# Rounding Wv behind the second instead of the fourth unit of scores in an eight-core attention and phase-network layer

## The edit

The two roundings of Wv move in the order of the first segment from behind `q2` (behind the fourth unit of scores, `s3`) to directly behind the second unit of scores, `s1`, ahead of `elk-`. Nothing else is changed.

```diff
-    first = """s0 elq- t0- s1 elk- s2 t1- q0 st0 n- s3 z0 q1 q2 W4a W5d st1 z1 q3 a0 k0 k1 z2 lnsc k2 a1 lnsh k3 elq z3 af0
+    first = """s0 elq- t0- s1 W4a W5d elk- s2 t1- q0 st0 n- s3 z0 q1 q2 st1 z1 q3 a0 k0 k1 z2 lnsc k2 a1 lnsh k3 elq z3 af0
         v0- v1- elk v2- v3- t0 v0 af1 vg- L0 v1 v2 F0 t1 L1 av0 mu n av1 v3 x0 vg ldx"""
```

## What the kernel has to compute

```python
xn = _layernorm(x, axis=-1)
# attention, per segment of 256 rows
def step(carry, inp):
    mem, z = carry
    q_s, k_s, v_s = inp
    sq = jax.nn.elu(q_s) + 1.0
    att_mem = sq @ mem / (sq @ z)
    sk = jax.nn.elu(k_s) + 1.0
    mem = mem + jnp.einsum('bhlk,bhlv->bhkv', sk, v_s)
    z = z + sk.sum(axis=-2, keepdims=True).transpose(0, 1, 3, 2)
    att_dot = jax.nn.softmax(jnp.einsum('bhik,bhjk->bhij', q_s, k_s) * scale, axis=-1)
    att = att_dot @ v_s
    att = gate * att_mem + (1.0 - gate) * att
    return ((mem, z), att)
# network
real = jnp.einsum('bti,io->bto', x, jnp.cos(theta + theta_noise))
imag = jnp.einsum('bti,io->bto', x, jnp.sin(phi + phi_noise))
return jnp.sqrt(real * real + imag * imag)
# layer
x = x + attention(xn) @ Wo + network(xn)
```

## Where the time went without the edit

| what | value |
|---|---|
| time, three runs | 579.24, 578.66, 579.20 us; median 579.2 |
| profiled execution, its own time | 579.16 us |
| its span, slowest core (core 3) | 577.6 us |
| spans of cores 0 to 7 | 573.9, 576.7, 573.3, 577.6, 572.9, 576.4, 573.4, 575.7 us |
| granted TensorE clock, cores 0 to 7 | 0.976, 0.973, 0.979, 0.973, 0.979, 0.972, 0.976, 0.974 |
| TensorE busy, core 3, whole span | 538.8 us (93%) |
| VectorE, ScalarE busy | 376.4 us (65%), 360.4 us (62%) |
| core 3, 40 to 50 us | TensorE 5.67 busy, clock 0.56, DMA share 0.92 |
| core 3, 50 to 60 us | TensorE 10.00 busy, clock 1.00, DMA share 0.30 |
| core 3, 60 to 70 us | TensorE 7.82 busy, clock 1.00, DMA share 1.02 |
| core 3, 140 to 573 us | TensorE 431.77 busy of 433.00, clock 1.00 |

### Its profile

One profiled execution on the slowest core, in us unless ns is written; L12 is line 12 of the kernel. 1 busy time (PEld: TensorE's weight loads), 2 busy tenths in 40 slices (PEclk: granted clock), 3 DMA queues, 4 the chain that ended last, 5 costly groups with the idle time before them and its releaser, 6 DMA issues.

```text
span 577.6 us, 11146 instructions; the slowest of 8 cores (572.9 to 577.6 us)
## 1 busy us (share of the span) xinstructions
PE 538.8 (93%) x4090; PEld 296.2 (51%) x4090; DVE 376.4 (65%) x611; ACT 360.4 (62%) x534; POOL 20.2 (3%) x30
## 2 busy tenths in 40 slices
PE   5738767999999999999999999999999999999996
PEld 2426444645644646464555646464645555464342
DVE  3456665569565776767576767678676767555555
ACT  2536767587774757567474747575665747475664
POOL 1011122000000000000000000000000000000000
PEclk9878986999999999999999999999999999999999
DMA  8994999995249576657866565777676654755454
GB/s 222 316 325 91 265 274 249 251 266 114 37 169 233 147 121 228 126 202 146 219 127 190 125 151 196 122 240 113 202 146 219 132 162 92 195 81 107 139 127 157
DMA packets 127944, 101.42 MB, mean 176 GB/s; under 512 B 107794, under 2 KB 107795, under 8 KB 127892
## 3 DMA queue, kind: packets, MB, share of 16 engines
q1 hardware_dynamic: 123012, 82.89, 56.2%
q0 software_dynamic: 4880, 17.83, 13.2%
HBM read 58.76 MB, written 16.78 MB: 131 GB/s over the span
## 4 chain that ended last, share of the span: by engine, by line
PE 88%; ACT 5%; DVE 2%; DMA 2%; issue 2%; SPq 0%; ACTq 0%; DVEq 0%
PE pd L621 38%; PE pd L366 19%; PE pd L594 10%; PE pd L440 10%; PE pm L466 4%; PE pm L549 3%; DMA xr_sb<-wq 2%; ACT Pn L479 2%; DVE nm L473 1%; PE pm L516 1%; PE pm L494 1%; PE pmem L534 1%; ACT sin_b L304 1%; PE pm L353 0%; ACT skn L423 0%
## 5 line engine op out<-in xcount | busy, mean ns | idle before, releaser
L479 ACT ACTIVATE Pn<-pm,nm 128x256 bf16<-128x256 f32 x256 | 100.6, 479 | 36.0 <-DVE nm L473 35.6
L473 DVE TENSOR_REDUCE nm<-pm 128x4 f32<-128x1024 f32 x64 | 78.4, 1224 | 65.1 <-PE pm L466 65.0
L621 PE MATMUL pd<-sin_b,xnT 128*128 128x512 bf16 x512 | 120.3, 379 | 0.0
L621 PE MATMUL pd<-cos_b,xnT 128*128 128x512 bf16 x512 | 119.1, 380 | 0.0
L621 PEld LDWEIGHTS pd<-cos_b,xnT 128*128 128x128 bf16 x512 | 47.5, 98 | 54.5 <-issue 1.1
L621 PEld LDWEIGHTS pd<-sin_b,xnT 128*128 128x128 bf16 x512 | 47.0, 98 | 53.3 <-issue 3.0
L634 ACT ACTIVATE rr<-pd 128x1024 bf16<-128x1024 f32 x32 | 32.8, 1027 | 60.9 <-PE pd L621 60.9
L366 PE MATMUL pd<-xnT,wq_b 128*128 128x256 bf16 x512 | 62.0, 280 | 4.4 <-ACT wq_b L204 3.1
L594 PE MATMUL pd<-wo_b,aT 128*128 128x512 bf16 x256 | 62.5, 380 | 0.0
L440 PE MATMUL pd<-wv_b,xnT 128*128 128x512 bf16 x256 | 60.6, 387 | 0.0
L366 PE MATMUL pd<-xnT,wk_b 128*128 128x256 bf16 x512 | 59.5, 273 | 0.3 <-DVE gt L261 0.3
(11 more groups left out here) (103 smaller groups left out, 520.5 us busy)
## 6 DMA issues: line engine op xcount, KB each, us to landing
x_sb<-x SPq DMA_DIRECT2D x32, 512.0 KB, 8.0
xr_sb<-x SPq DMA_DIRECT2D x16, 1024.0 KB, 6.6
y<-xr_sb SPq DMA_DIRECT2D x31, 512.0 KB, 3.1
xr_sb<-wq SPq DMA_DIRECT2D x2, 1024.0 KB, 10.6
cos_b<-wk SPq DMA_DIRECT2D x2, 1024.0 KB, 16.3
sin_b<-wv SPq DMA_DIRECT2D x2, 1024.0 KB, 17.9
stg<-th POOLq DMA_DIRECT2D x2, 1024.0 KB, 11.3
stg<-thn POOLq DMA_DIRECT2D x2, 1024.0 KB, 12.0
```

The lines of the kernel that those rows point to most:

```text
L473: T["nm", a] = m0free[0] = dve.put(lambda e: e.reduce_max(nm[:, o:o + 4], M0[:, :].rearrange("p (g c) -> p g c", c=256), axis=AX.X, negate ...
L479: t = act.put(lambda e, h=h, g=2 * bank + sl: e.activation(Pn[u][:, 256 * h:256 * h + 256], M0[:, 256 * g:256 * g + 256], AF.Exp, bias=nm[ ...
L621: t = pe.put(lambda e, kt=kt: e.matmul(Dp[k][:, 512 * half:512 * half + 512], xt[:, 256 * kt + 128 * u:256 * kt + 128 * u + 128], w_b[:, 1 ...
```

## Measured

About level: a run takes 0.22% less time than it did.

The changed kernel takes 578.49 us (median of 20 runs) against 579.26 us before (median of 20). The ratio is 0.9978, with a 95% interval of 0.9970 to 0.9987: faster by about a fifth of a per cent. In a second measurement of both kernels on one chip, the ratio was 0.9989 (0.9978 to 0.9999).

A forecast was written before the change was run, and what follows sets the result against it. TensorE is busy nearly without a gap from about 140 us, so only a shorter start-up reaches the end. The sum was 579.2 - 2.0 - 0.3 + 0.1 = 577.0 us, range 574.6 to 579.0.

The forecast's parts named there:

- Both roundings fit into idle time: Start-up: ScalarE's 1.93 us rounding fits 2.18 us idle before the third exponentials, VectorE's 1.22 into 1.40 before the third maximum.
- The noise is issued some 10 us earlier: GpSimd's queue: piece 1's noise, before at 54.84 us, goes some 10 us earlier; ScalarE's 2.03 us wait for it goes.
- A cost of 0 to 0.3 us for the move: Start-up on ScalarE and VectorE: both moved roundings fit into idle time, so the move costs 0 to 0.3 us.
- +0.1 for this cost: Last term of the forecast sum, 579.2 - 2.0 - 0.3 + 0.1 = 577.0 us.
- a further -0.3 us: Third term of the forecast sum, 579.2 - 2.0 - 0.3 + 0.1 = 577.0 us.
- The slow cores gain about 2.0 us: First two sines: without ScalarE's wait and most of TensorE's 2.68 us idle, slow cores gain about 2.0 us, fast little.
- The clock can add or take one or two us: Clock, 0.62 to 0.81 by core between 82 and 100 us: can add or take one or two us.
- The strongest way to the other side, 580.5 us: Earlier phases compete with x's loads or roundings miss the third scores; TensorE's clock falls longer: about 580.5 us; slower 0.10.

## Review

### Why the prediction was right in its sign and too large in its size

**The main cause.** The change makes the kernel faster because ScalarE, on the cores that had this wait, no longer waits 1.5 to 2.0 us for the noise of the second phase piece (piece 1), the transfer that stood in GpSimd's queue behind a load that waited for Wv's rounding. Moving that one transfer ahead of the load, with the roundings where they were, gave the same: 578.80 us against 579.37, ratio 0.9982 (0.9972 to 0.9992). The gain is 0.8 us (579.26 to 578.49) and not the 2.2 us forecast because the time is that of the slowest of eight cores. In the profile before, the two cores whose TensorE clock returned late did not have the wait, and one of them, which had also started late, stood at 576.7 us right behind the slowest, at 577.6. In the mean the slowest core went from 577.87 to 576.74 and 577.08 us in two measurements of the changed kernel.

**Both roundings fit into idle time: right.** The third exponentials, for which they had to be done, start 7.50 us behind the first ones on core 3; before it was 7.51.

**The noise is issued some 10 us earlier: right.** It was 9.6 us (45.25 against 54.84 us on core 3), and none of the 32 cores waits for it in the four profiles in which it could go early (the changed kernel twice, the one with only ScalarE's rounding moved, the one with only the noise moved ahead). In the profile before, three of eight cores did.

**A cost of 0 to 0.3 us for the move: right, at its upper end, for a reason not named.** ScalarE's copy of the state's transpose starts 11.06 to 11.08 us behind the first exponentials on all 16 cores with ScalarE's rounding at the old place, and 11.35 to 11.38 on all 32 with it moved. Moving VectorE's rounding or leaving it made no difference. TensorE's transposes stand behind this copy, so the 0.3 us pass on. On the cores whose clock returned early, all of it is left at ScalarE's table load for the first sines (25.85 to 25.87 us behind the first exponentials against 25.56 to 25.58). On the late ones about half is left: two late cores on which the clock fell 1.39 us ahead of the first exponentials took 27.37 us to this point with the rounding moved and 27.22 without. The slowest core of each profile with the wait gone was a late one, so the change pays 0.15 us there rather than 0.3. The sum itself had +0.1 for this cost, and a further -0.3 us for which the prediction gives no reason.

**The slow cores gain about 2.0 us: this is the mis-sized term.** The slowest core gained 0.8. The step treated the slow cores (1, 3, 5 and 7) as one kind. They were two. First core 3 and then core 1, both before, with ScalarE's table load and the first two sines:

```profile
62.50 1.28 ACT L304 ACT_TABLE_LOAD   x1
63.80 2.00 ACT L304 ACTIVATE cos_b<-stg,cb 128x2048 bf16<-128x2048 f32 x1
67.83 2.00 ACT L304 ACTIVATE cos_b<-stg,cb 128x2048 bf16<-128x2048 f32 x1 [2.03 <-DMA stg<-thn]
```

```profile
65.53 1.28 ACT L304 ACT_TABLE_LOAD   x1
66.82 4.04 ACT L304 ACTIVATE cos_b<-stg,cb 128x2048 bf16<-128x2048 f32 x2
```

Core 1 reaches this point 3 us later; by then the noise has landed, and it has next to nothing to gain. In the changed kernel core 1 has the table load at 65.53 us again, and its two sines take 3.90 us instead of 4.04. From the table load to the end of the span every core without a wait takes 510.9 to 512.5 us, in every profile. A core with the wait takes 513.5 to 515.5. So each span is a sum: the start of the first exponentials, from there to the table load 25.6 or 25.9 us (clock back early) or 27.2 to 27.8 (late), then 511 to 512, plus what the wait costs.

On the core that has it the wait costs more than its own length. Core 3 before lost 3.9 us against core 1 behind the table load (515.1 against 511.2), with a wait of 2.03. By the starts of the same VectorE instructions, core 3 was 3.0 us ahead of core 1 before the sines, 1.0 ahead at 71 us (the wait), 0.4 ahead at 85 us and 0.9 behind at 102 us. The 1.9 us behind the wait are lost around a stretch at the low clock, which lasted from 82.9 to 96.6 us on core 3 and from 85.1 to 91.9 us on core 1. The stretch from 92 to 98 us, core 3 first, then core 1, both before (the third number from the end is the granted clock):

```profile
92.00:98.00 6.00, 4.73 (x46) 2.39 (x43) 3.35 (x6) 5.29 (x4) 1.27 (x2) 0.62 1.05 205
```

```profile
92.00:98.00 6.00, 4.74 (x74) 3.06 (x75) 4.03 (x9) 5.49 (x5) 1.49 (x2) 1.00 1.06 198
```

Between 92 and 98 us the granted clock is 0.62 on the core that waited and 1.00 on the one that did not. So the three waiting cores had 2.2 to 3.9 us to gain (514.1 to 515.1 against 511.2 to 511.9 on cores without a wait), less the 0.3, and the late ones next to nothing. With the stream held back until late cores waited too, the kernel took 581.85 us, 3.1 us over the changed kernel measured beside it: that is what the wait costs when the slowest core has it.

**The clock can add or take one or two us: right, but it is luck and not the change.** The clock falls to 0.50 at 33 to 39 us, ahead of all that the change moves. When it returns goes with how far ahead of the first exponentials it fell: on all 26 cores with 1.52 us or more it came back 46.6 to 49.5 us into the span, on all 22 with 1.49 us or less between 50.6 and 56.2 us. This holds with ScalarE's rounding at the old place (16 cores, 5 of them late) and at the new one (32 cores, 17 late) alike, so the moved rounding does not shift the border, and the larger share of late cores was settled before anything moved. The late return costs 1.5 to 2.1 us up to the table load. That it is luck is an inference from this sorting; why the clock falls when it does stays open. The Trainium skill, "TensorE: Matmul & The Clock Gate", Part 1, says of the matmuls at the low clock when a kernel warms up that their number is "run-variable" for one kernel. The traces show the same of a later stretch: core 3 of the same changed kernel was at 0.50 between 50 and 52 us in one execution and at 1.00 in another.

**The strongest way to the other side, 580.5 us** by earlier phases that compete with the loads, or roundings that come too late: neither was seen. The third exponentials start as early as before, and between 40 and 140 us no computing engine waits for a transfer on any of the 32 cores of the four profiles with the noise early.

What stays open: why the first exponentials start anywhere between 34.7 and 39.6 us, which now sets the slowest core together with the clock, was not looked into; nor was the move of the roundings priced without any change in the stream.

### What to carry to other kernels

The time of eight independent cores is a maximum. Before a saving is counted, look for the wait in every core's trace, and ask where the slowest core without it stands: that difference (0.9 us in the profile here), and not what the wait costs the core that has it (2.03 us of waiting, 3.9 us in all), bounds the gain. A transfer in an in-order queue waits for everything ahead of it; if only one transfer is urgent, moving it ahead was here as good as making its predecessor's condition come true early (578.80 and 578.78 us).

### What the runs showed of the hardware

One more instruction ahead in ScalarE's list moved a delay of 0.3 us from one instruction to its neighbour. Before, the state's copy waited 1.99 us for TensorE and the fourth exponentials 1.16 us for VectorE; with the rounding put ahead they waited 2.30 and 0.56 us. As it is on all 32 cores with the rounding moved and on none of the 16 without, and does not depend on VectorE's rounding, it looks like a cost of a place in the list, but no run isolated that.

A wait of 1 to 2 us on ScalarE at about 66 us went, on six of the seven cores that had one, with more time at the low clock between 92 and 101 us, and on the seventh with a low stretch at 72 to 75 us; from the table load to the end these cores took 2.3 to 4.3 us more than 511.2 us. Two of the 41 cores without a wait had a second low stretch at 92 to 96.5 us as well, and took about 1 us more than the others. Why a wait brings more of the low clock is not shown.
